# One core, 32 sequences through attention pooling, adapter, diffusion step and expert MLP: reordered opening, one product in plain fp32, and the slots of the second sequence's projection and the first one's mixing

## The chip, the cores and the metric

The kernel runs on one core of a Trainium2 chip. The metric is the device time of one execution in microseconds; shown is the median of three. The engines are named as in the profile: PE (TensorE), PEld (its weight loads), DVE (VectorE), ACT (ScalarE), POOL (GpSimd), SP (SyncE, which issues most DMAs).

## The reference

`x` is 32 sequences of 128 tokens by 512 features in fp32. Four layers follow one another, each added to `x`. Each sequence chooses its mask, its adapter and its expert.

```python
x = x + L0(x)
x = x + L1(x)
x = x + L2(x)
x = x + L3(x)
# L0, attention pooling:
attn_in = jnp.tanh(jnp.einsum('bsd,da->bsa', hidden, W1) + b1)
scores = jnp.einsum('bsa,a->bs', attn_in, v)
p = softmax(where(mask, scores[:, None, :], NEG_INF))
pooled = jnp.einsum('bjl,bld->bjd', p, hidden) / cnt[..., None]
# L1, adapter: Wd = down_w[profile_ids], and so on
z = relu(einsum('bsh,bhk->bsk', hidden, Wd) + bd)
y = hidden + einsum('bsk,bkh->bsh', z, Wu) + bu
out = (y - mu) * rsqrt(var + EPS) * g + b
# L2, diffusion: three-point stencils along both axes, and zR*y*(1-y)
# L3, MLP: 512 -> 2048 -> 384 shared and 128 of the chosen expert
h = gelu(einsum('bni,ih->bnh', x, W1) + b1)
shared_x = einsum('bnh,ho->bno', h, W2) + b2
expert_x = einsum('bnh,bhp->bnp', h, We[indices]) + be[indices]
```

## The kernel before, in words

The work is done in 16 pairs of sequences, 256 tokens each. For pair p the MLP (L3) runs in 16 slots t = 0 to 15, one for each block of 128 hidden features. A slot is `mlp_in(p, t)` (L956, 12 matmuls of 256 columns), then a piece of the front of the next pair, then `mlp_out(p, t-1)` (L973, 6 matmuls of 512 columns). The front is L0, L1 and L2 of pair s = p + 1; `front_piece(p, t)` (L1069) says which piece of it PE does in which slot, by the table `STEADY`, whose two numbers are the slots for sequence j = 0 and j = 1 of the pair. ACT, DVE and POOL follow the same table in their own `step` functions, and SP loads by the table `LOADS`. The order on each engine is thus written out by hand, and semaphores join the engines.

Most matmuls are made of fp32 operands split into two fp32r parts, `hi` and `lo`: three products (hi by hi, hi by lo, lo by hi) stand for one. ACT makes the hi part and DVE the lo part. Others are plain fp32 matmuls, which the profile shows as two instructions each.

The pieces of the front on PE, in the loop that runs pairs 2 to 14:

- slot 0: the inner product of the tokens with L0's `W1` (L1085, split, 12 matmuls). For it ACT splits the whole `xT` at the end of each pair (`split_xT`, L575) and DVE makes its lo part (L929); the split `W1` of L0 is made once, in pair 0 (ACT L617, DVE L889).
- slot 1: the scores (L984).
- slots 2 and 5 (`u`): the projection of sequence 0, then 1, by the adapter's down weights (`project`, L988, plain). Since (p D) W = p (D W), the down projection is made ahead of the pooling.
- slots 4 and 6 (`pt`): the transpose of the attention weights (L994).
- slots 5 and 7 (`pool`): the mixing of the projected tokens (`mix_projected`, L999) and the pooling itself (`split_product`, L1013 to L1017).
- slots 7 and 9 (`up`): the up projection; the rest of the table is the normalisation and L2. At slot 15 the result is turned (`turn_x3`, L1005).

SP loads the down weights of sequence 1 in slot 3 (`LOADS["down"]`, first number), into the one buffer `dw_sb`, which sequence 0's projection has just left. Ahead of that load, in the same slot, stand two loads of expert weights (L286), which wait for `mlp_out(p, 1)`, done in slot 2 (`load_experts`). PE waits for the down weights in `front_piece` (L1093).

The opening does the front of pair 0 with nothing beside it. SP loads L0's weights and `xT` in halves, then `x`, the adapters of both sequences and the MLP's weights in groups of two blocks (`load_shared` and `load_weights`, groups 0 to 7; 5 to 7 inside pair 0). ACT turns these groups into hi parts (`split_weights_hi`, L488 and L491), DVE into lo parts (L705, L710); in the opening and in pair 0 this is done block by block among the other work. POOL makes masks, two square roots, neighbour sums and the residual.

```python
STEADY = dict(split_x=(1, 3), u=(2, 5), pt=(4, 6), pool=(5, 7), up=(7, 9), norm=(8, 10), q=(9, 11), react=(11, 13),
LOADS = dict(down=(3, 6), lnb=(6, 9), up=(6, 9), ub=(8, 10), gain=(9, 11), shift=(9, 11), xT=7, x=14)
```

Of the kernel before, what the change touches and what calls it, by code (L numbers as in the profile page):

```python
# [13 lines left out]
P = 128  # L14
# [15 lines left out]
STEADY = dict(split_x=(1, 3), u=(2, 5), pt=(4, 6), pool=(5, 7), up=(7, 9), norm=(8, 10), q=(9, 11), react=(11, 13),  # L30
# [4 lines left out]
SPLIT_L0_AT = 6  # L35
# [26 lines left out]
def build(nc, x, xT, pt, prof, zXYR, expert, l0_w1, cols_src, dw, db, uw, ub, lng, lnb,  # L62
          w1, w2, b2, we, be, out):
    with ExitStack() as ctx:
# [13 lines left out]
        shapes = dict(w1=[P, DC, HID], w2e=[P, HC, W2C], l0_w1=[P, DC, P])  # L78
        with ExitStack() as loaded:
            w1_raw, w2e_raw, l0_w1_raw = (loaded.enter_context(nc.sbuf_tensor(f"{n}_raw", shape, F32))  # L80
                                                  for n, shape in shapes.items())
        w1_lo, w2e_lo, l0_w1_lo = (sb(f"{n}_lo", shape, F32R) for n, shape in shapes.items())
        w1_hi, w2e_hi, l0_w1_hi = (sb(f"{n}_hi", shapes[n], F32R) for n in ("w1", "w2e", "l0_w1"))
# [14 lines left out]

# [3 lines left out]
        xT_hi, xT_lo = (a[:, :].rearrange("p (c n) -> p c n", c=DC) for a in scratch)  # L102
# [98 lines left out]
        xT_hi_made, xT_lo_made = sem("xT_hi_made"), sem("xT_lo_made")  # L201
        l0_hi_made, l0_lo_made = sem("l0_hi_made"), sem("l0_lo_made")
# [18 lines left out]
        def _(sp):  # L221
# [103 lines left out]
            def opening():  # L325
                for h in range(2):
                    half_c, half_rows = slice(h * DC // 2, (h + 1) * DC // 2), slice(h * D // 2, (h + 1) * D // 2)
                    sp.dma_start(l0_w1_raw[:, half_c, :], l0_w1[half_rows, :].rearrange("(c p) n -> p c n", p=P)).then_inc(hid_in[h], 16)
                    sp.dma_start(xT_v[:, half_c, :], xT[half_rows, 0:TOK].rearrange("(c p) n -> p c n", p=P)).then_inc(hid_in[h], 16)
                load_x(0)  # L330
# [8 lines left out]
                es = [index(1, j) for j in range(2)]  # L339
                for j in range(2):  # L340
                    load_expert(0, j, es[j], w_in[0])
                load_norm_bias(e[0], 0, 0)
                load_up(e[0], 0, 0)
# [5 lines left out]
                load_gain(e[1], 1, 1)  # L349
                load_weights(1, es)  # L350
# [134 lines left out]
        def _(act):  # L485
# [89 lines left out]
            def split_xT(s):  # L575

                act.wait_ge(x3_made, 2 * s)
                act.wait_ge(xT_in, 16 * s)
                act.copy(xT_hi, xT_v).then_inc(xT_hi_made, 1)

            def opening():
                act.dma_start(idx[:, 0, :], prof).then_inc(idx_in, 16)
                act.dma_start(idx[:, 1, :], expert).then_inc(idx_in, 16)
                act.dma_start(cols[:, :], cols_src).then_inc(cols_in, 16)
                act.dma_start(pt_i, pt.rearrange("a n -> (a n)").partition_broadcast(P)).then_inc(pt_in, 16)
# [8 lines left out]
                copy_u(0, 0, u_of[0])  # L594
                split_weights_hi(0)
                copy_u(0, 1, u_of[1])
                for j in range(2):
                    copy_weights(0, j, at_of[j])
                for j in range(2):
                    plain_bottleneck(0, j, zT_of[j])  # L600
                split_weights_hi(1)
# [6 lines left out]
                split_weights_hi(3)  # L608

            def step(p, front):  # L610
                s = p + 1
                more = front and not (isinstance(s, int) and s == NPAIR - 1)
                first = isinstance(p, int) and p == 0
                for t in range(HC):
                    hidden(p, t)
                    if first and t == SPLIT_L0_AT:
                        act.copy(l0_w1_hi[:, :, :], l0_w1_raw[:, :, :]).then_inc(l0_hi_made, 1)  # L617
# [4 lines left out]
                    for j in range(2 if front else 0):  # L622
# [8 lines left out]
                        if t == STEADY["pool"][j] and first:  # L631
                            plain_bottleneck(s, j, zT_of[0])
                        if t == STEADY["pool"][j] and not first:
                            bottleneck(s, j)
# [3 lines left out]
                    if first and t + 4 < HC:  # L638
                        split_weights_hi(t + 4)
# [4 lines left out]
                if front:  # L644
                    split_turned(s, 0)
                if more:
                    split_xT(s + 1)
# [537 lines left out]
```

## Time and profile before

| | |
|---|---|
| median of three runs | 889.74 us (889.64 to 890.98) |
| the profiled execution, its own time | 891.44 us |
| its span, first to last instruction | 889.4 us |
| PE busy | 871.8 us, 98% |
| weight loads busy | 786.8 us, 88% |
| DVE busy | 627.7 us, 71% |
| ACT busy | 465.9 us, 52% |
| POOL busy | 105.6 us, 12% |
| DMA, mean over the span | 143 GB/s, 126.74 MB |

The profiled execution is 1.7 us above the median of the others, and 2.0 us of it lie outside the span. A "chain of waits" is the sequence of work followed back from the last instruction. "Busy" of PE counts the time in which at least one matmul is under way. Matmuls overlap: the distance between the starts of two following ones is what each costs, and not its own duration.

### The profile page before, as it was taken

How to read it: one execution, taken by the hardware profiler on the slowest of the kernel's cores; microseconds unless marked ns; L12 is line 12 of the kernel's file. 1: busy time of each engine (PE TensorE's matmuls, PEld its weight loads, DVE VectorE, ACT ScalarE, POOL GpSimd, SP SyncE). 2: the span in 40 equal slices, each digit the busy share in tenths (PEclk: the TensorE clock that was granted, in tenths of full speed). 3: DMA queues.
4: the chain of work that ended last, by engine and by line, in shares of the span. 5: the costliest groups of instructions: out<-in, count | busy, mean ns of one | idle time of the engine just before them, and what ended most of it. 6: DMA issues, size and time to landing. Idle time of an engine off the chain costs nothing.

```text
span 889.4 us, 18877 instructions
## 1 busy us (share of the span) xinstructions
PE 871.8 (98%) x5574; PEld 786.8 (88%) x5574; DVE 627.7 (71%) x1322; ACT 465.9 (52%) x1000; POOL 105.6 (12%) x144
## 2 busy tenths in 40 slices
PE   7898999999999999999999999999999999999998
PEld 5777899999998999999999999998989999999897
DVE  4979768577686867768587786857767686776721
ACT  2476555556455454645555554464555555554432
POOL 1111100111110011100111110011110111110100
PEclk9999999999999999999999999999999999999999
DMA  8976355453635536354453734546354453633300
GB/s 247 346 210 193 100 152 152 122 153 112 187 109 140 161 114 187 100 165 142 123 143 117 195 106 137 153 123 178 102 169 136 124 154 111 199 107 102 107 1 24
DMA packets 150550, 126.74 MB, mean 143 GB/s; under 512 B 17336, under 2 KB 118328, under 8 KB 150524
## 3 DMA queue, kind: packets, MB, share of 16 engines
q1 hardware_dynamic: 150088, 126.35, 48.2%
q8 instruction: 12, 0.20, 0.1%
q10 hardware_dynamic: 436, 0.08, 0.1%
q14 instruction: 14, 0.11, 0.0%
HBM read 102.26 MB, written 8.39 MB: 124 GB/s over the span
## 4 chain that ended last, share of the span: by engine, by line
PE 93%; DVE 4%; issue 1%; SPq 1%; ACT 0%; DMA 0%; DVEq 0%; ACTq 0%
PE h_ps L956 40%; PE acc L973 39%; PE turn L988 3%; PE sc L1085 2%; PE wide L1005 1%; PE sc L999 1%; PE wide L1013 1%; PE turn L1013 1%; PE turn L1005 1%; PE wide L1017 1%; PE wide L1015 1%; PE turn L1015 1%; PE turn L1017 1%; PE sc L984 1%; DVE w2e_lo L710 0%
## 5 line engine op out<-in xcount | busy, mean ns | idle before, releaser
L506 ACT ACTIVATE h_hi<-h_ps,cols 128x256 fp32r<-128x256 f32 x192 | 91.4, 476 | 297.0 <-PE h_ps L956 297.0
L748 DVE TENSOR_TENSOR h_lo<-h_ps,h_hi 128x256 fp32r<-128x256 f32 x256 | 108.1, 422 | 179.4 <-ACT h_ps L508 177.2
L973 PE MATMUL acc<-w2e_hi,h_hi 128*128 128x512 f32 x512 | 214.1, 418 | 4.8 <-DVE h_lo L748 4.6
L973 PE MATMUL acc<-w2e_lo,h_hi 128*128 128x512 f32 x512 | 201.2, 393 | 0.0
L973 PE MATMUL acc<-w2e_hi,h_lo 128*128 128x512 f32 x512 | 200.4, 391 | 0.0
L956 PEld LDWEIGHTS h_ps<-x3T_hi,w_hi 128*128 128x128 f32 x1024 | 155.6, 189 | 20.1 <-issue 0.3
L956 PE MATMUL h_ps<-x3T_lo,w_hi 128*128 128x256 f32 x1024 | 164.4, 283 | 0.0
L956 PE MATMUL h_ps<-x3T_hi,w_lo 128*128 128x256 f32 x1024 | 164.3, 283 | 0.0
L956 PE MATMUL h_ps<-x3T_hi,w_hi 128*128 128x256 f32 x1024 | 163.1, 282 | 0.1
L508 ACT ACTIVATE h_ps<-h_ps,cols 128x256 f32<-128x256 f32 x256 | 114.7, 448 | 55.6 <-PE h_ps L956 49.2
L956 PEld LDWEIGHTS h_ps<-x3T_lo,w_hi 128*128 128x128 f32 x1024 | 141.0, 191 | 0.0
L956 PEld LDWEIGHTS h_ps<-x3T_hi,w_lo 128*128 128x128 f32 x1024 | 140.8, 191 | 0.0
L973 PEld LDWEIGHTS acc<-w2e_hi,h_lo 128*128 128x128 f32 x512 | 96.2, 188 | 22.1
L973 PEld LDWEIGHTS acc<-w2e_hi,h_hi 128*128 128x128 f32 x512 | 96.8, 189 | 19.9 <-issue 5.4
L715 DVE TENSOR_TENSOR w2e_lo<-w2e_raw,w2e_hi 128x512 fp32r<-128x512 f32 x120 | 106.2, 885 | 6.5 <-ACT w2e_hi L499 6.4
L973 PEld LDWEIGHTS acc<-w2e_lo,h_hi 128*128 128x128 f32 x512 | 97.0, 189 | 13.0 <-issue 0.5
L499 ACT CAST w2e_hi<-w2e_raw 128x512 fp32r<-128x512 f32 x120 | 74.5, 621 | 0.0
L460 POOL TENSOR_TENSOR res<-x,b_sb 128x384 f32<-128x384 f32 x32 | 33.0, 1030 | 317.3 <-DMA out_x<-res 302.9
L446 POOL TENSOR_TENSOR rstd<-vpe,half 128x1 f32<-128x1 f32 x32 | 18.4, 574 | 338.6 <-DVE vpe L807 338.6
L450 POOL TENSOR_TENSOR ya<-xt 128x510 f32<-128x510 f32 x32 | 33.2, 1036 | 84.3 <-DVE xt L817 84.3
L720 DVE TENSOR_TENSOR scratch<-xt,scratch 128x512 fp32r<-128x512 f32 x28 | 26.8, 959 | 20.4 <-ACT scratch L527 20.4
L746 DVE CAST h_hi<-h_ps 128x256 fp32r<-128x256 f32 x64 | 26.9, 420 | 13.1 <-ACT h_ps L508 13.1
(151 smaller groups left out, 1026.0 us busy)
## 6 DMA issues: line engine op xcount, KB each, us to landing
w2e_raw<-in_we SPq DMA_DIRECT2D x256, 128.0 KB, 2.3
scratch<-xt SPq DMA_DIRECT2D x60, 224.0 KB, 3.4
xt<-in_x SPq DMA_DIRECT2D x16, 512.0 KB, 3.6
out_x<-res SPq DMA_DIRECT2D x32, 256.0 KB, 2.1
dw_sb<-in_dw SPq DMA_DIRECT2D x31, 256.0 KB, 4.1
lnb_sb<-in_lnb SPq DMA_DIRECT2D x31, 256.0 KB, 4.2
uw_sb<-in_uw SPq DMA_DIRECT2D x31, 256.0 KB, 4.2
ub_sb<-in_ub SPq DMA_DIRECT2D x31, 256.0 KB, 3.8
```

What stands on the lines that cost most here:

```text
L450: pool.tensor_tensor(ya[:, j, 1:D - 1], xt[:, j, 0:D - 2], xt[:, j, 2:D], ALU.add).then_inc(nb_made, 1)
L460: pool.tensor_tensor(res[:, j, 0:SH], x3[:, j, 0:SH], b2_sb[:, :], ALU.add).then_inc(res_made, 1)
L499: act.copy(experts_of(w2e_hi, c), experts_of(w2e_raw, c)).then_inc(e_hi_made, 1)
L506: act.activation(h_hi[:, t % 2, :], h_slot(t), ACT.Gelu, bias=b1_sb[:, t:t + 1]).then_inc(hi_by_act, 1)
L508: act.activation(h_slot(t), h_slot(t), ACT.Gelu, bias=b1_sb[:, t:t + 1]).then_inc(gelu_made, 1)
L715: dve.tensor_tensor(experts_of(w2e_lo, c), experts_of(w2e_raw, c), experts_of(w2e_hi, c).bitcast(F32), ALU.subtract).then_inc(e_lo_made, 1)
L720: dve.tensor_tensor(wide_lo[j], source, wide_hi[j].bitcast(F32), ALU.subtract).then_inc(wide_lo_made[j], 1)
L746: dve.tensor_copy(h_hi[:, t % 2, :], h_slot(t)).then_inc(hi_by_dve, 1)
L748: dve.tensor_tensor(h_lo[:, t % 2, :], h_slot(t), h_hi[:, t % 2, :].bitcast(F32), ALU.subtract).then_inc(h_lo_made, 1)
L956: last = pe.matmul(h_slot(t), w[:, c, t * P:(t + 1) * P], v[:, c, :], start=(c == 0 and i == 0), stop=(c == DC - 1 and i == 2))
L973: last = pe.matmul(acc[j][:, :], v[:, t % 2, j * P:(j + 1) * P], w[:, t, cols], start=(t == 0 and i == 0), stop=(t == HC - 1 and i == 2))
L988: last = pe.matmul(dst, xT_v[:, c, j * P:(j + 1) * P], adapter(2 * s + j)[0][:, c, :], start=(c == 0), stop=(c == DC - 1))
```

## The change

1. The inner product of slot 0 becomes plain fp32 in all pairs. The split of L0's `W1` (ACT L617, DVE L889) and that of `xT` (ACT L579, DVE L929) are gone.
2. `u` becomes (2, 4), and the mixing gets a slot of its own, `z` = (6, 7), where it was with the pooling in (5, 7). Sequence 1's projection thus follows sequence 0's transpose in slot 4, and sequence 0's mixing follows sequence 1's transpose in slot 6. ACT's and DVE's parts that belong to the mixing move with it. `LOADS` is as before.
3. The opening is reordered. ACT issues L0's weights and no longer `cols` and `pt`, which SP issues. SP issues `x` behind the down weights, and MLP group 0 behind the adapters. ACT splits the MLP's blocks 0 and 1 only after the attention weights and bottlenecks are done, and block 4 is split in the opening. DVE makes the lo part of block 0 around the turned result. One warming matmul fewer is made between the two halves.

```diff
-STEADY = dict(split_x=(1, 3), u=(2, 5), pt=(4, 6), pool=(5, 7), up=(7, 9), norm=(8, 10), q=(9, 11), react=(11, 13),
+STEADY = dict(split_x=(1, 3), u=(2, 4), pt=(4, 6), z=(6, 7), pool=(5, 7), up=(7, 9), norm=(8, 10), q=(9, 11), react=(11, 13),
...
-                    sp.dma_start(l0_w1_raw[:, half_c, :], l0_w1[half_rows, :].rearrange("(c p) n -> p c n", p=P)).then_inc(hid_in[h], 16)
                     sp.dma_start(xT_v[:, half_c, :], xT[half_rows, 0:TOK].rearrange("(c p) n -> p c n", p=P)).then_inc(hid_in[h], 16)
-                load_x(0)
+                sp.dma_start(pt_i, pt.rearrange("a n -> (a n)").partition_broadcast(P)).then_inc(pt_in, 16)
+                sp.dma_start(cols[:, :], cols_src).then_inc(cols_in, 16)
...
-                load_shared(0)
+                load_x(0)
...
+                load_weights(0, es)
                 load_weights(1, es)
...
-                copy_u(0, 0, u_of[0])
+                for j in range(2):
+                    copy_u(0, j, u_of[j])
+                for j in range(2):
+                    copy_weights(0, j, at_of[j])
+                for j in range(2):
+                    plain_bottleneck(0, j, zT_of[j])
                 split_weights_hi(0)
...
                 split_weights_hi(3)
+                split_weights_hi(4)
...
-                    if first and t == SPLIT_L0_AT:
-                        dve.wait_ge(l0_hi_made, 1)
-                        dve.wait_ge(hid_done, 2)
-                        dve.tensor_tensor(l0_w1_lo[:, :, :], l0_w1_raw[:, :, :], l0_w1_hi[:, :, :].bitcast(F32),
-                                          ALU.subtract).then_inc(l0_lo_made, 1)
...
-                    else:
-                        pe.wait_ge(xT_lo_made, p)
-                        pe.wait_ge(l0_lo_made, 1)
-                        for c in range(DC):
-                            for i, (w, v) in enumerate(((l0_w1_hi, xT_hi), (l0_w1_hi, xT_lo), (l0_w1_lo, xT_hi))):
-                                last = pe.matmul(sc[:, 0, :], w[:, c, :], v[:, c, :], start=(c == 0 and i == 0),
-                                                 stop=(c == DC - 1 and i == 2))
+                    pe.wait_ge(xT_in, 16 * s)
+                    for c in range(DC):
+                        last = pe.matmul(sc[:, 0, :], l0_w1_raw[:, c, :], xT_v[:, c, :], start=(c == 0),
+                                         stop=(c == DC - 1))
...
-                    if t == STEADY["pool"][j]:
+                for j in range(2):
+                    k = 2 * s + j
+                    if t == STEADY["z"][j]:
                         if j == 1:
                             pe.wait_ge(z_made, k)
                             need(pe, side_lo_made[0], 2 * (s - SPLIT_FROM) + 2)
                         mix_projected(s, j, zT_of[0])
+                    if t == STEADY["pool"][j]:
```

The order on PE in slot 4 of the loop over pairs 2 to 14, first before, from the last part of `mlp_in` (`h_ps`) through the transpose (`small<-ident,prob`) to `mlp_out` (`acc`):

```order
L956 MATMUL h_ps<-x3T_lo,w_hi 128x256 x4
L59 REGISTER_ALU
L993 REGISTER_ALU [waits at_made,side_lo_made1]
L994 MATMUL small<-ident,prob 128x128 [waits soft_made]
L967 REGISTER_ALU
L973 MATMUL acc<-w2e_hi,h_hi 128x512 [waits h_lo_made]
```

and now, where the projection (`turn<-dw_sb,xT_raw`) has come in between:

```order
L933 MATMUL h_ps<-x3T_lo,w_hi 128x256 x4
L58 REGISTER_ALU
L970 REGISTER_ALU [waits at_made,side_lo_made1]
L971 MATMUL small<-ident,prob 128x128 [waits soft_made]
L965 MATMUL turn<-dw_sb,xT_raw 128x128 [waits u_copied,x3T_lo_made,xT_in,dw_in1]
L965 MATMUL turn<-dw_sb,xT_raw 128x128 x3
L944 REGISTER_ALU
L950 MATMUL acc<-w2e_hi,h_hi 128x512 [waits h_lo_made]
```

The four matmuls of sequence 1's projection, with their wait for its down weights (`dw_in1`), have moved from slot 5 to slot 4, and `mlp_out` of slot 4 stands behind that wait.

The start of SP's queue in the opening, before (`l_w_raw` is L0's weight, `res` holds the second sequence's down weights):

```order
L328 DMA l_w_raw<-in_l_w 128x2x128
L329 DMA xT_raw<-in_xT 128x2x256
L328 DMA l_w_raw<-in_l_w 128x2x128
L329 DMA xT_raw<-in_xT 128x2x256
L230 DMA xt<-in_x 128x2x512
L223 TENSOR_LOAD idx [waits idx_in]
L223 ISA x2
L246 ISA
L246 DMA dw_sb<-in_dw 128x4x128
```

and now:

```order
L324 DMA xT_raw<-in_xT 128x2x256 x2
L325 DMA b_sb<-in_pt 128x32
L326 DMA cols<-in_cols 128x18
L219 TENSOR_LOAD idx [waits idx_in]
L219 ISA x2
L242 ISA
L242 DMA dw_sb<-in_dw 128x4x128
```

The wait for the indices now stands behind four DMAs, two of them small, and ahead of `x`; the indices' own DMAs are third and fourth on ACT's queue, where they were first and second.

ACT in the opening, before, from the first copy of a projection (`th<-turn`) to the copies of the attention weights (`prob`):

```order
L533 COPY th<-turn 128x128 [waits sc_done,u_done]
L488 CAST w_hi<-w_raw 128x4x128 [waits w_in0]
L491 CAST w2e_hi<-w2e_raw 128x640
L533 COPY th<-h_ps 128x128 [waits sc_done,u_done]
L538 COPY prob<-small 128x128 [waits pT_done]
L538 COPY prob<-h_ps 128x128 [waits pT_done]
```

and now:

```order
L528 COPY th<-turn 128x128 [waits sc_done,u_done]
L528 COPY th<-h_ps 128x128 [waits sc_done,u_done]
L533 COPY prob<-small 128x128 [waits pT_done]
L533 COPY prob<-h_ps 128x128 [waits pT_done]
L557 ACTIVATE th<-sc,db_sb 128x128 [waits db_in0,zT_done]
L557 ACTIVATE th<-acc,db_sb 128x128 [waits db_in1,zT_done]
L483 CAST w_hi<-w_raw 128x4x128 [waits w_in0]
```

The split of MLP block 0, with its wait for weight group 0, has moved behind both copies and both bottlenecks.

## Rows read from the trace of the kernel before

**Rows 1.** Windows of one whole pair: length, busy of PE, PEld, DVE, ACT, POOL, clock, DMA.
```profile
255.50:308.66 53.16, 53.16 (x345) 48.42 (x344) 38.65 (x82) 28.65 (x62) 6.42 (x8) 1.00 0.49 142
```
**Rows 2.** Chain of waits: start, length, what; inner product plain (pair 0) and split.
```profile
37.76 1.73 PE sc L1078 x8
...
257.09 1.48 PE sc L1085 x12
```
**Rows 3.** Timeline of PE, slots 4 and 5: start, duration, line, what, shape, count.
```profile
269.67 0.27 PE L994 MATMUL small<-ident,prob 128*128 128x128 f32 x1
269.70 0.48 PE L973 MATMUL acc<-w2e_hi,h_hi 128*128 128x512 f32 x1
270.02 0.39 PE L973 MATMUL acc<-w2e_lo,h_hi 128*128 128x512 f32 x1
...
273.53 1.06 PE L988 MATMUL turn<-dw_sb,xT_raw 128*128 128x128 f32 x8
...
274.34 0.48 PE L973 MATMUL acc<-w2e_hi,h_hi 128*128 128x512 f32 x1
```
**Rows 4.** Down weights of two pairs: SP's issues, their landings in that order, PE's transpose.
```profile
266.83 0.37 SPq L246 DMA_DIRECT2D dw_sb<-in_dw  x1
...
426.30 0.37 SPq L246 DMA_DIRECT2D dw_sb<-in_dw  x1
...
DMA to landing us min/median/max: 2.9/2.9/2.9
...
DMA to landing us min/median/max: 2.7/2.7/2.7
...
429.12 0.27 PE L994 MATMUL small<-ident,prob 128*128 128x128 f32 x1
```
**Rows 5.** Down weights in the opening: SP's issue, its landing, the projection on PE.
```profile
4.27 0.39 SPq L246 DMA_DIRECT2D dw_sb<-in_dw  x1
...
DMA to landing us min/median/max: 6.6/6.6/6.6
...
11.03 1.05 PE L988 MATMUL turn<-dw_sb,xT_raw 128*128 128x128 f32 x8
```
**Rows 6.** The same in pair 1: issue, landing, PE's transpose of slot 4.
```profile
107.41 0.37 SPq L246 DMA_DIRECT2D dw_sb<-in_dw  x1
...
DMA to landing us min/median/max: 4.8/4.8/4.8
...
110.21 0.27 PE L994 MATMUL small<-ident,prob 128*128 128x128 f32 x1
```
**Rows 7.** The same in pair 0: issue, landing, PE's transpose of slot 4.
```profile
47.73 0.37 SPq L246 DMA_DIRECT2D dw_sb<-in_dw  x1
...
DMA to landing us min/median/max: 5.1/5.1/5.1
...
52.28 0.27 PE L994 MATMUL small<-ident,prob 128*128 128x128 f32 x1
```
**Rows 8.** Opening: timelines of PE, ACT and DVE, and a window (columns as in rows 1).
```profile
14.08 0.30 PE L994 MATMUL small<-ident,prob 128*128 128x128 f32 x1 [1.10 <-DVE prob L783]
...
14.92 0.62 ACT L488 CAST w_hi<-w_raw 128x512 fp32r<-128x512 f32 x1 [1.69 <-DMA w2e_raw<-in_we]
...
11.29 0.42 DVE L769 TENSOR_TENSOR prob<-sc,prob 128x256 f32<-128x256 f32 x1 [1.54 <-PE sc L984]
...
16.90:20.20 3.30, 3.30 (x8) 1.75 (x7) 0.81 (x2) 1.25 (x4) 0.00 (x0) 0.50 1.06 353
```
**Rows 9.** DVE in slot 6 of pair 0, and the rest of pair 0 as a window.
```profile
61.82 0.69 DVE L889 TENSOR_TENSOR l_w_lo<-l_w_raw,l_w_hi 128x512 fp32r<-128x512 f32 x1 [2.97 <-ACT l_w_hi L617]
...
60.30:89.40 29.10, 26.03 (x154) 21.94 (x152) 26.97 (x49) 19.54 (x40) 3.55 (x4) 1.00 0.57 163
```
**Rows 10.** DMA in windows ahead of the down weights of pair 0: last columns share and GB/s.
```profile
16.00:40.00 24.00, 19.96 (x108) 14.85 (x109) 19.40 (x34) 9.81 (x20) 3.61 (x4) 0.93 1.08 343
40.00:53.00 13.00, 11.49 (x76) 10.32 (x75) 11.09 (x27) 9.85 (x20) 3.71 (x4) 1.00 1.01 301
```

More of the change, by code:

```diff
@@ L335, in opening @@
                 load_down(e[1], 1, 1)
-                load_shared(0)
+                load_x(0)
+                load_norm_bias(e[0], 0, 0)
+                load_up(e[0], 0, 0)
                 for j in range(2):
                     load_down_bias(e[j], j, j)
[L339 to L343, printed above, removed]
                 load_norm_bias(e[1], 1, 1)
@@ L349, in opening @@
                 load_gain(e[1], 1, 1)
+                es = [index(1, j) for j in range(2)]
+                load_weights(0, es)
                 load_weights(1, es)
@@ L608, in opening @@
                 split_weights_hi(3)
+                split_weights_hi(4)
             def step(p, front):
                 s = p + 1
-                more = front and not (isinstance(s, int) and s == NPAIR - 1)
                 first = isinstance(p, int) and p == 0
@@ L630, in step @@
                                 round_weights(s, j)
-                        if t == STEADY["pool"][j] and first:
+                        if t == STEADY["z"][j] and first:
                             plain_bottleneck(s, j, zT_of[0])
+                        if t == STEADY["z"][j] and not first:
+                            bottleneck(s, j)
                         if t == STEADY["pool"][j] and not first:
-                            bottleneck(s, j)
                             split_up(s, j)
@@ L637, in step @@
                             reaction(s, j)
-                    if first and t + 4 < HC:
+                    if first and 0 < t and t + 4 < HC:
                         split_weights_hi(t + 4)
@@ L643, in step @@
                             split_experts_hi(p + ahead, c)
[L644 to L647, printed above, removed]
-                if front:
-                    split_turned(s, 1)
+                for j in range(2 if front else 0):
+                    split_turned(s, j)
             opening()
@@ L872, in opening @@
                                              ALU.mult, ALU.add).then_inc(x3_made, 1)
-                for j in range(2):
-                    split_turned(0, j)
+                split_turned(0, 0)
+                split_w1_lo(0)
+                split_turned(0, 1)
+                split_w2_lo(0)
                 for w in (1, 2):
@@ L880, in step @@
                 s = p + 1
-                more = front and not (isinstance(s, int) and s == NPAIR - 1)
                 first = isinstance(p, int) and p == 0
@@ L908, in step @@
                         if t == STEADY["pool"][j] and not first:
+                            split_wide_lo(adapter(k)[1], j, 2 * (s - SPLIT_FROM) + 2)
+                        if t == STEADY["z"][j] and not first:
                             split_side_lo(zT_of[0], j, 2 * (s - SPLIT_FROM) + 2)
-                            split_wide_lo(adapter(k)[1], j, 2 * (s - SPLIT_FROM) + 2)
                         if t == STEADY["norm"][j]:
@@ L926, in step @@
                     split_turned(s, j)
-                if more:
-                    dve.wait_ge(xT_hi_made, s)
-                    dve.tensor_tensor(xT_lo, xT_v, xT_hi.bitcast(F32), ALU.subtract).then_inc(xT_lo_made, 1)
             opening()
```

36 lines of the change are left out of this document (10 added, 26 removed).

## The prediction, made before the change was run

> **What bounds the kernel now.** First the window of one whole pair: PE is busy for all of its 53.16 us at the full clock (1.00 of 2.4 GHz), DVE for 38.65 and ACT for 28.65 [rows 1]. The reader is to see that between pairs 1 and 15 the only currency is PE's own time: what DVE or ACT are spared there is worth nothing, and each 0.1 us put on PE's queue, as work or as wait, is paid once per pair. Second, the chain of waits gives the inner product in both forms, since pair 0 has it plain already [rows 2]. Third, PE's timeline of the slots that are rebuilt [rows 3], beside SP's issues of the down weights and their landings [rows 4 to 7], since the projection that moves waits for them. Last the opening and pair 0, where PE does wait [rows 8, 9], and what the DMA engines do meanwhile [rows 10]. The sum is made against the profiled execution's own 891.4 us, which stands 1.7 us above the median of the runs shown, 889.7; what I forecast as a difference I put on the median.
>
> **Inner product in plain fp32: +3.5 us.** Split, its 12 matmuls take 1.48 us of PE; plain, its 8 instructions take 1.73 us [rows 2]. Both are distances on a PE without idle time, so the difference, 0.25 us, is on the path. It falls due in the 14 pairs 1 to 14 (pair 0 has it plain, pair 15 has no front): 14 x 0.25 = 3.5 us. The splits of xT on ACT and DVE that go in return lie beside a full PE [rows 1] and give nothing.
>
> The row says that plain costs 1.17 times three split products. The Trainium skill (FP8 and Floating Point Precision, TensorE Precision Notes) says that true fp32 takes four passes where the split takes three here, which speaks against the change more strongly: 4/3 of 1.48 is 1.97, and the sum would hold 6.9 us in place of 3.5. The row decides, because it is the same operation in the same kernel.
>
> **Fewer changes between fp32r and fp32: 0.** A gain would need a toll at the change. The transpose costs 0.03 us to the next start, and the matmul behind it lasts 0.48 where the next lasts 0.39: 0.12 us for one plain instruction. The projection costs 273.53 to 274.34, that is 0.81, and the same 0.09: 0.90 for eight, 0.11 each [rows 3]. One alone and eight together have the same price, so putting the projection behind a transpose, and one mixing behind the other, saves 0.01 us each. I take nothing. The mixing's later slot leaves one slot in place of two between it and the up projection of sequence 0. ACT and DVE have some 2.8 us for it and need two short ACT operations and one DVE one, so I cost it at nothing; if that cover went, it would be some tenths per pair.
>
> **The wait for the down weights, 13 pairs: +2.0 us.** This is the term that the difference in code hides. Sequence 1's projection moves from slot 5 to slot 4, and the load that feeds it does not move: SP issues it in slot 3 behind two expert loads that wait for an `mlp_out` of PE. It is thus tied to PE's progress, and no earlier start makes up for it. In one pair it is issued at 266.83 and lands 2.9 us later, 269.73, in another at 426.30, landing at 429.00 [rows 4]. PE gets there, behind the transpose, at 269.70 [rows 3] and 429.15 [rows 4]. From a landing to the first matmul that waits for it the opening shows 4.27 + 6.6 = 10.87 to 11.03, 0.16 us [rows 5]. So the projection would start at 269.89 and 429.16, where it could at 269.70 and 429.15: waits of 0.19 and 0.01 us. Behind it stand `mlp_out` of slot 4 and everything else on PE. I take 0.15, nearer to the first, 13 pairs (2 to 14), 2.0 us; the bounds are 0 and 0.3 each, 0 and 4 us. Nothing excludes zero: a load 0.2 us quicker hides all of it. Before, a whole slot and 3.8 us lay between landing and use (269.73 to 273.53).
>
> **The same in pair 1: +2.1 us.** There the load took 4.8 us, 107.41 to 112.21, against a transpose at 110.21 [rows 6]: 112.21 + 0.16 less 110.21 + 0.03 is 2.1 us. It was hidden in slot 5 and is not in slot 4. The nearest row is the pair's own, so I take 2.1; if the slowness was chance, it is 0.2, and that is the other end.
>
> **Opening and pair 0: -1.6 us, where the parts promise 6.** In the opening ACT waits 1.69 us for MLP weights and starts its two casts, of which the first takes 0.62, at 14.92, while the transposes of 14.08 wait to be copied; the copies come after the casts, some 1.8 us late. Behind this pause the clock falls to 0.50 (1.2 GHz) from 16.9 to 20.2, which doubles what lies in it: 1.6 us. DVE waits 1.54 us at 11.29 for the first scores, and xT now comes without small loads ahead of it [rows 8]. Together 5.0 us earlier at the start of pair 0. But the DMA engines are full all the time from 16 to 53 us (share 1.08 and 1.01, 343 and 301 GB/s) [rows 10], and the same bytes, `x`, adapters, seven weight groups, stand ahead of the down weights that pair 0's slot 4 now asks for. They landed at 47.73 + 5.1 = 52.83, PE was there at 52.28 [rows 7] and would now be there at 47.3. SP starts its loads later than before, as it waits for indices that are no longer first. I put the landing between 50.5 and 54, and take 52.0. Then the projection runs from 52.16 to 53.05, `mlp_out` starts 0.7 us later than right behind the transpose of 52.28, as before, and the 1.1 us of mixing and projection that no longer stand in slot 5 leave PE 0.4 to 0.5 us ahead. So the opening's gain is spent in one wait for a load. From slot 6 on pair 0 is DVE's (26.97 of 29.10 us, PE 26.03), and it begins there 2.97 us late, for L0's split weights: an ACT cast and 0.69 us of DVE, both gone [rows 9], 1.1 us. 0.5 + 1.1 = 1.6 us. Block 0's lo part, 0.7 us of DVE moved to the start of pair 0, is covered by the wait in slot 4; without this wait it would cost that. The bounds are a gain of 6 us, if the down weights come in time, and a loss of 0.4 with a landing at 54.
>
> **Sum:** 3.5 + 2.0 + 2.1 - 1.6 = +6.0 us, 891.4 to 897.4 in the profiled form, on the median 889.7 + 6.0 = **895.7 us**.
>
> **Rivals.**
> 1. *The opening's gain survives* (faster). The mechanism is the landing of pair 0's down weights: at 48 us or before, all 6 us are kept, and what brings that about, loads that go faster, takes 0.2 us from the others too. Then 3.5 + 0 + 0.2 - 6.0 = -2.3: 887.4 us. For it speaks that the engines moved 301 GB/s from 40 to 53 us and 343 before that, so they can do more in the second stretch; against it that even 343 there would bring the landing forward by 1.6 us only [rows 10]. Chance 0.09.
> 2. *It survives, but PE waits in each pair.* 3.5 + 2.0 + 0.2 to 2.1 - 6.0 = -0.3 to +1.6: some 890.5 us. Chance 0.14.
> 3. *All loads come in time but pair 0's:* 3.5 + 0 + 0.2 - 1.6 = +2.1: 891.8 us. For it speaks the pair at 426 with its 0.01 us [rows 4]. Chance 0.12.
> 4. *Longer waits.* The wait in pair 0, 4.7 us of idle PE, lowers the clock, as idle PE did ahead of 16.9 [rows 8], and the work behind it pays up to 1.6 us; or the steady wait is 0.3: up to 4 in place of 2. +6.0 + 1.6 + 2.0 = +9.6: 899.3 us. Chance 0.13. The Trainium skill (TensorE: Matmul & The Clock Gate, HAM oscillation) says that waits between bursts of matmuls put the clock back to its lower level; the trace agrees at 16.9.
>
> That the change does not do what it says is excluded by the order of PE's queue.
>
> **How the numbers follow.** The forecast as it stands has the chance 0.52. A measurement of this kernel can tell about 0.2% from no change, 1.8 us, so "same" is 888.0 to 891.5. Faster is rival 1, 0.09. Same is rival 2 and a third of rival 3, 0.14 + 0.04 = 0.18. Slower has the forecast, rival 4 and the rest of rival 3, 0.52 + 0.13 + 0.08 = 0.73. The range must leave out no more than 2 in 10: rival 1, half of rival 2 and what lies above rival 4's own time, 0.09 + 0.07 + 0.04, so 890.3 to 899.3.
>
> **What would show it.** Right: in the profile after, the group of the inner product at 1.73 us per pair and pairs of 53.16 + 0.25 + the wait; idle time of PE before the projection in slot 4, put down to the DMA of `dw_sb`, over 3 us in pair 0, some 2 in pair 1 and 0.1 to 0.2 in the others; landings near 52 in pair 0 though pair 0 starts some 5 us earlier. Wrong: no idle time there at all, or whole pairs shorter than 53.4 us, which would mean a toll between the matmul kinds that I could not see; or a pair 0 that ends over 3 us earlier than before.

## The result, and the profile after it

The changed kernel takes 900.8 us in the median of four runs (899.83 to 902.26); beside them the kernel before took 890.24 (four runs, 889.64 to 890.98). The ratio is 1.0112, 95% interval 1.0098 to 1.0127. By the ratio the change costs 10.0 us, and by the difference of the two medians 10.6; below I use the ratio. I had forecast 895.7 in a range of 890.3 to 899.3, so the time lies above the range. The profiled execution took 900.26 us, its span 898.2 against 889.4 before, and these 8.8 us are what the traces can share out. They are less than the 10.6 because the execution profiled before was 1.2 us above the 890.24 and the one after 0.5 below the 900.8.

PE is busy for 878.8 us now. First windows of the trace of after (columns as in rows 1): the opening, pair 0, pair 1, one steady pair, and pairs 2 to 14 together.

```profile
0.00:33.18 33.18, 25.52 (x133) 20.01 (x133) 21.89 (x60) 10.99 (x24) 6.11 (x20) 0.96 0.89 270
33.18:99.56 66.38, 58.73 (x339) 51.01 (x338) 52.64 (x97) 39.18 (x77) 6.50 (x8) 0.94 0.68 209
99.56:153.02 53.46, 53.46 (x342) 48.46 (x340) 37.25 (x81) 27.81 (x61) 6.27 (x8) 1.00 0.46 135
260.20:313.67 53.47, 53.47 (x341) 48.45 (x340) 38.17 (x81) 27.80 (x61) 6.43 (x8) 1.00 0.46 139
153.02:848.93 695.91, 695.32 (x4421) 629.83 (x4420) 494.85 (x1041) 361.96 (x793) 83.14 (x104) 1.00 0.47 137
```

The same stretches of the kernel before, where one steady pair is [rows 1]:

```profile
0.00:36.10 36.10, 26.60 (x135) 20.29 (x135) 23.34 (x61) 10.68 (x24) 6.12 (x20) 0.95 0.94 287
36.10:95.92 59.82, 55.25 (x336) 48.04 (x337) 51.73 (x97) 40.44 (x79) 7.26 (x8) 1.00 0.70 209
95.92:149.20 53.28, 53.28 (x345) 48.39 (x344) 37.93 (x82) 28.65 (x62) 6.30 (x8) 1.00 0.47 136
149.20:840.14 690.94, 690.94 (x4474) 629.30 (x4473) 501.35 (x1054) 371.63 (x805) 83.08 (x104) 1.00 0.47 138
```

Read them as a subtraction: the opening is 2.9 us shorter, pair 0 is 6.6 longer, pair 1 0.2, pairs 2 to 14 together 5.0; that is 8.8. Most of the loss is thus in one pair of sixteen. The third column from the right, the granted clock, names the first suspect: 0.94 in that pair. PE's timeline in slot 4 of pair 0 shows the other:

```profile
49.96 0.27 PE L971 MATMUL small<-ident,prob 128*128 128x128 f32 x1
54.59 2.08 PE L965 MATMUL turn<-dw_sb,xT_raw 128*128 128x128 f32 x8 [4.36 <-DMA dw_sb<-in_dw]
56.32 0.77 PE L950 MATMUL acc<-w2e_hi,h_hi 128*128 128x512 f32 x1
```

The transpose of [rows 7] now stands at 49.96 instead of 52.28, and behind it PE is idle for 4.36 us until the down weights land. The projection then takes 2.08 us where [rows 3] had 1.06, and the `mlp_out` matmul 0.77 where it had 0.48: windows give the clock.

```profile
30.40:37.20 6.80, 6.07 (x26) 5.80 (x27) 6.17 (x10) 4.60 (x7) 0.00 (x0) 0.50 1.05 338
...
54.59:57.70 3.11, 3.11 (x11) 2.87 (x12) 0.00 (x0) 1.00 (x3) 0.00 (x0) 0.50 0.91 298
```

It is at 0.50 (1.2 GHz) behind the wait, and also from 30.4 to 37.2, where PE has been idle twice at the end of the opening, for 2.24 and 0.84 us:

```profile
28.96 0.65 PE L982 MATMUL turn<-ident,x 128*128 128x128 f32 x4 [2.24 <-DVE x L854]
...
31.13 1.12 PE L982 MATMUL wide<-ident,x 128*128 128x128 f32 x4 [0.84 <-DVE x L854]
```

The load's own rows, SP's issue and the landing, to be set beside [rows 7]:

```profile
48.85 0.37 SPq L242 DMA_DIRECT2D dw_sb<-in_dw  x1
...
DMA to landing us min/median/max: 5.7/5.7/5.7
```

Issued at 48.85 (before 47.73), landed at 54.55 (before 52.83): 1.7 us later, while PE asks 2.3 us earlier. SP is late by its own queue: ahead of this load the profile shows it waiting 2.7 us for the indices now, and in neither kernel more than 0.4 us for PE. Its first down weights go out at 6.39, where they went at 4.27 [rows 5], and its last load of the opening goes out 1.4 us later too. That load before, then after:

```profile
37.54 0.48 SPq L371 DMA_DIRECT2D b_sb<-in_b  x1
```
```profile
38.90 0.57 SPq L366 DMA_DIRECT2D b_sb<-in_b  x1
```

In the steady pairs the inner product has the duration in the chain of waits that pair 0's had before [rows 2], and some pairs wait for their down weights. The chain and PE's timeline:

```profile
261.80 1.73 PE sc L1054 x8
```
```profile
703.11 0.71 PE L965 MATMUL turn<-dw_sb,xT_raw 128*128 128x128 f32 x4 [0.30 <-DMA dw_sb<-in_dw]
```

The waits are uneven. From one inner product to the next, pairs 2 to 13 take between 53.37 and 53.94 us; five of them are within 0.1 us of the 53.34 that e7 below shows without any wait, and four (53.81, 53.70, 53.69 and 53.94) carry most of the loss.

### The profile page after: what moved, and what is told of

It is laid out like the page before. It is cut to its first block, busy times and chain, and to the rows that moved or that the text cites. A ratio compares the mean times of both kernels' runs of the same rounds, so it can differ in the third digit from the quotient of the medians.

```text
span 898.2 us, 18703 instructions
## 1 busy us (share of the span) xinstructions
PE 878.8 (98%) x5516; PEld 790.1 (88%) x5516; DVE 620.0 (69%) x1307; ACT 454.4 (51%) x985; POOL 104.8 (12%) x144
## 4 chain that ended last, share of the span: by engine, by line
PE 89%; SPq 5%; DMA 2%; DVE 2%; issue 1%; ACT 0%; ACTq 0%; POOL 0%; DVEq 0%
PE h_ps L933 38%; PE acc L950 37%; PE turn L965 3%; PE sc L1054 3%; DMA dw_sb<-in_dw 2%; SPq L282 2%; PE sc L976 1%; PE wide L990 1%; PE wide L992 1%; PE wide L982 1%; PE turn L982 1%; PE turn L990 1%; PE turn L992 1%; PE wide L994 1%; PE turn L994 1%
## 5 line engine op out<-in xcount | busy, mean ns | idle before, releaser
L933 PE MATMUL h_ps<-x3T_hi,w_hi 128*128 128x256 f32 x1024 | 166.5, 285 | 0.0
```

The source lines that it names most:

```text
L933: last = pe.matmul(h_slot(t), w[:, c, t * P:(t + 1) * P], v[:, c, :], start=(c == 0 and i == 0), stop=(c == DC - 1 and i == 2))
```

## The experiments

Each was timed in five rounds beside the kernel before, whose medians were 891.5 (e1 to e4), 891.2 (e5 to e8), 891.5 (e9 to e11) and 891.6 (e12). I compare by the ratios, with their 95% intervals in brackets. My theory after the result: the parts cost little alone, and the loss is an interaction of the opening with the slot of the projection, through one late load. The rival: each part costs what it costs, in sum.

**e1: the inner product alone.** The kernel before with this edit, and without the splits of `xT` and of the layer's weights:

```diff
-                        pe.wait_ge(xT_lo_made, p)
-                        pe.wait_ge(l0_lo_made, 1)
...
-                            for i, (w, v) in enumerate(((l0_w1_hi, xT_hi), (l0_w1_hi, xT_lo), (l0_w1_lo, xT_hi))):
+                        last = pe.matmul(sc[:, 0, :], l0_w1_raw[:, c, :], xT_v[:, c, :], start=(c == 0),
```

> The kernel before with one part of the change alone: the inner product in plain fp32, without the splits of xT and of the layer's weights; slots and opening as before. First theory (the size of the product decides, as rows 2 said): 0.25 us more in each of 14 pairs, nothing gained from the split weights that go in pair 0, so 890.2 + 3.5 = 893.7. Second theory (my forecast's other term was right, and the 2.97 us on VectorE were on the path): 893.7 - 1.1 = 892.6. Third (four passes at full price): 890.2 + 6.9 = 897.1.

Ratio 1.0032 [1.0020, 1.0044], +2.9 us. Windows of pair 0 and of a steady pair:

```profile
34.98:95.03 60.05, 55.42 (x336) 48.08 (x337) 50.76 (x96) 39.28 (x77) 6.36 (x8) 1.00 0.72 217
255.11:308.47 53.36, 53.36 (x341) 48.41 (x340) 38.03 (x81) 27.83 (x61) 6.44 (x8) 1.00 0.48 141
```

A steady pair is 0.20 longer than [rows 1], pair 0 0.23. The times cannot part the first theory (+3.5) from the second (+2.4); pair 0 can, since it had the plain product already and only lost the split weights: it is no shorter. PE's three waits in its slots 11 to 14 are 0.43, 1.72 and 0.91 us, as they were before. The 2.97 us that DVE had waited for the split weights [rows 9] were not on the path. Four passes at full price (+6.9) are excluded.

**e2: the slots alone.**

```diff
-STEADY = dict(split_x=(1, 3), u=(2, 5), pt=(4, 6), pool=(5, 7), ...
+STEADY = dict(split_x=(1, 3), u=(2, 4), pt=(4, 6), z=(6, 7), pool=(5, 7), ...
```

> The kernel before with the slots alone: sequence 1's projection in slot 4, its mixing order as in the change; opening and inner product as before. Theory (the wait for the down weights is what slots cost): about 0.15 us in a pair as in the changed kernel's trace, 2.0 to 2.4 in all, and in pair 0 a wait of about 0.5 because the weights land near 52.8 and the projection stands ready at 52.3: 890.2 + 2.7 = 892.9, TensorE idle before line L965's or its counterpart's matmul by a DMA of dw_sb. Rival (the slot is short, but the wait is made good by a shorter slot 5): within 0.5 of 890.2.

Ratio 1.0024 [1.0015, 1.0032], +2.1 us. In slot 4 of pair 0:

```profile
53.02 1.16 PE L990 MATMUL turn<-dw_sb,xT_raw 128*128 128x128 f32 x8 [0.45 <-DMA dw_sb<-in_dw]
```

The wait is 0.45 us, near the 0.5 expected from the landing of [rows 7] with PE at its old pace, and the clock stays up.

**e3: the opening alone** (DMA order, ACT, DVE and PE of the opening as in the change).

> The kernel before with the reordered opening alone. First theory (the opening's gain is eaten in pair 0 even without the slots): pair 0 starts near 33.2 instead of 36.1 (2.9 earlier), slot 0 is 1.9 longer for the lowered clock, and in slot 5 the projection waits about 1.5 for down weights that land at 54.5, so pair 1 starts near 95.9 to 96.5 and the time is 890.2 to 891. Second theory (the slots made the whole loss, the opening alone keeps its gain): 887.3, pair 1 starting at 93.0. Third (clock lowered over more of pair 0): 892 to 893.

Ratio 0.9985 [0.9976, 0.9993], -1.3 us: the opening alone is a small gain. On the base of 890.2 this is 888.9, between the first theory's 890.2 to 891 and the second's 887.3. The opening is 3.1 us shorter, pair 0 2.8 longer. First the window of pair 0, then PE's timeline in slot 3:

```profile
33.02:95.60 62.58, 56.91 (x337) 49.34 (x337) 53.66 (x98) 40.50 (x79) 6.90 (x8) 0.97 0.75 225
```
```profile
47.12 0.47 PE L974 MATMUL acc<-w2e_hi,h_hi 128*128 128x512 f32 x1 [2.31 <-DVE h_lo L749]
```

I had it eaten by a lowered clock in slot 0 and a wait in slot 5. What ate it was slot 3: PE waits 2.31 us for `h_lo`, and behind that the clock is at 0.50 from 47.9 to 51.3. Both my first and my second theory missed the place.

**e4: opening and slots together**, that is, the changed kernel with the split product.

> The changed kernel with the split inner product put back, so the opening and the slots as changed. If the terms add, 900.8 - 3.5 = 897.3. If the opening and the slots together make more than the sum of each alone, this run minus 890.2 is more than e2 and e3 added: by the theory that the projection in slot 4 stands a slot closer to a late landing, 4.4 us of wait and 1.6 us at the lowered clock belong to neither alone, and pair 1 starts near 99.5 here. Rival: the sum of e2 and e3 gives it.

Ratio 1.0069 [1.0057, 1.0081], +6.1 us, where e2 and e3 add up to +0.8. The interaction is 5.3 us, and its rows are those of the changed kernel:

```profile
54.30 2.08 PE L991 MATMUL turn<-dw_sb,xT_raw 128*128 128x128 f32 x8 [4.83 <-DMA dw_sb<-in_dw]
```

The rival, a plain sum, falls. By the ratios e4 is 3.8 us below the changed kernel (3.5 expected, 2.9 by e1), and its pair 1 starts at 100.00 (99.5 expected). With the product's 2.9 this makes 9.0 of the 10.0 us, within the intervals.

**e5: one number of the change put back**, `u=(2, 4)` to `u=(2, 5)`.

> The changed kernel with one number put back: sequence 1's projection in slot 5 instead of 4 (mixing order, opening and plain product as changed). Theory (the loss in pair 0 is the projection standing a slot too near to late down weights): they land near 54.5 and the projection now stands ready near 53.0, so the wait falls from 4.4 to at most 1.5 us and the clock stays up after it; the steady pairs lose their waits, about 1.5 to 2.0 in all. The time is that of the parts alone, 1.0032 times 0.9985 = 1.0017 of before, 892 to 893.5. Rival (the pair's other moves, the mixing order, cost): it stays above 1.004 of before.

Ratio 1.0042 [1.0029, 1.0055]: 6.2 us of the 10.0 are gone, though the mixing order is kept. The wait of pair 0 for its down weights is 0.17 us:

```profile
54.76 1.16 PE L965 MATMUL turn<-dw_sb,xT_raw 128*128 128x128 f32 x8 [0.17 <-DMA dw_sb<-in_dw]
```

It is shorter than the 1.5 I wrote, because PE has waited 2.06 us in slot 3 already, and the ratio is higher than the 1.0017 of the parts: in its trace the clock was at 0.50 from 29.9 to 33.3, at the end of the opening, and again from 47.0 to 50.4, behind slot 3's wait. By its time e5 does not refute the rival, whose mark was 1.004. The pairs do: each of e5's is 53.38 us, against e1's 53.36, so the mixing order costs some 0.02 us in a pair.

**e6: PE kept busy in the wait.** This adds 18 products of which nothing is used.

```diff
+                        if j == 1 and isinstance(p, int) and p == 0:
+                            pe.wait_ge(u_copied, k)
+                            for _ in range(18):
+                                pe.matmul(u_of[0], vrep[:, :], vrep[:, :], start=True, stop=True)
                         pe.wait_ge(dw_in[j], 16 * (s + 1))
```

> The changed kernel with 18 products of 128 columns (4.0 us at 0.223 each, results thrown away) in pair 0's slot 4 ahead of the wait for the down weights, so that TensorE is busy where it stood idle for 4.4 us. Theory (1.6 us of the loss is the clock at its lower level from 54.3 to 57.7 after that idle time): the wait ends at the same instant, the clock stays up, and pair 1 starts 1.5 to 1.7 us earlier, about 97.9 against 99.56; ratio to before 1.0112 - 0.0018 = 1.0094. Rival (the clock falls whatever the engine does there, or the time was only the wait's): no difference to the changed kernel, 1.011.

Ratio 1.0123 [1.0101, 1.0144]. The interval holds the changed kernel's 1.0112 and not my 1.0094, so as a time the expectation failed; the six runs scatter from 899.0 to 905.2. The mechanism is in the trace all the same, PE's timeline and then a window:

```profile
51.59 4.18 PE L1065 MATMUL turn<-vrep 128*128 128x128 f32 x36
55.79 1.16 PE L965 MATMUL turn<-dw_sb,xT_raw 128*128 128x128 f32 x8
...
58.17 0.63 PE L933 MATMUL h_ps<-x3T_hi,w_hi 128*128 128x256 f32 x4
```
```profile
55.79:58.90 3.11, 3.11 (x21) 2.85 (x22) 0.00 (x0) 1.41 (x3) 0.00 (x0) 1.00 1.01 333
```

From the projection's start to the next `mlp_in` lie 2.38 us at a clock of 1.00, where the changed kernel took 3.83 (54.59 to 58.42), of which 3.11 at 0.50. The lowered clock costs 1.45 us there. The added products did not delay the projection: SP issued the load at 50.03, it landed 5.7 us later, at 55.73, and the projection starts at 55.79. So the clock fell in the changed kernel and in e4 behind an idle PE (4.36 and 4.83 us), and did not fall here, where PE was busy. In this profiled execution pair 1 starts at 99.31, only 0.25 us ahead of the changed kernel's, because pair 0 started 1.34 later: what is spared here is within what the opening varies by. That the whole kernel gains it is not shown.

**e7: the load moved, nothing on PE.** The down weights of sequence 1 go ahead of the expert loads, in pair 0 ahead of slot 0's shared weights:

```diff
+                    down_at = 0 if first else LOADS["down"][0]
+                    if front and t == down_at:
+                        sp.wait_ge(u_done, 2 * s + 1)
+                        load_down(e1, 1, 2 * s + 1)
                     if experts_at(t, LOAD_EXPERTS):
```

> The changed kernel with one load moved in SyncE's queue: the down weights of sequence 1 ahead of the expert weights in slot 3 of each pair, and in pair 0 ahead of the shared weights of slot 0, as soon as the buffer is free. Nothing on TensorE moves. Theory (the late landing is the whole interaction): issued near 43.4 they land by 49.5, so pair 0's wait of 4.4 and the 1.6 at the lowered clock go, and the steady waits of 1.4 to 2.2 too: 900.8 - 7.4 = 893.4, ratio 1.003 to 1.005. Rival (the queue is full, so what is moved ahead makes the weights behind it late): a new wait for the shared weights in pair 0 takes back 2 us or more.

Ratio 1.0017 [1.0008, 1.0026], better than the 1.003 to 1.005 expected: 8.5 of the 10.0 us are gone with one load per pair in another place of the queue. Windows of pair 0, of pair 1, and of pairs 2 to 14:

```profile
32.33:93.54 61.21, 55.41 (x337) 48.09 (x338) 52.84 (x97) 39.18 (x77) 6.51 (x8) 1.00 0.76 230
93.54:146.89 53.35, 53.35 (x341) 48.42 (x340) 37.23 (x81) 27.81 (x61) 6.26 (x8) 1.00 0.48 136
...
146.89:840.31 693.42, 693.42 (x4421) 629.21 (x4420) 494.72 (x1041) 361.50 (x793) 83.14 (x104) 1.00 0.49 137
```

Pair 0 is 5.2 us shorter than in the changed kernel and pairs 2 to 14 together 2.5; pair 0's load is issued at 42.80 and lands 3.6 us later. The opening is 0.85 us shorter in this trace (32.33 against 33.18), though the edit does not touch it, so up to that much of the 8.5 may be scatter. Inside pair 0, counted from one `mlp_in` to the next, slot 4 is 5.31 us shorter (4.58 against 9.89). Slot 0 is 1.84 shorter, since the clock is not lowered there, and slot 3 is 2.00 longer by its wait for `h_lo`, which takes that back. The rival, that the loads behind would be late in its place, did not come about: PE's remaining waits here are for `h_lo`, 2.26 us in slot 3 and 0.50 in slot 4.

**e8: a version that keeps the opening's gain.** The kernel before with the new opening, e7's load, and two moves on ACT, shown against the changed kernel's lines:

```diff
-                split_weights_hi(0)
-                split_weights_hi(1)
                 act.wait_ge(tab, TAB_OPS)
                 reaction(0, 0)
+                split_weights_hi(0)
                 reaction(0, 1)
+                split_weights_hi(1)
...
-                    if first and 0 < t and t + 4 < HC:
+                    if first and t != 1 and 0 < t and t + 4 < HC:
+                        if t == 2:
+                            split_weights_hi(5)
                         split_weights_hi(t + 4)
```

> A version meant to beat both: the kernel before (split product, its slots) with the reordered opening, the early load of the down weights as in e7, on ScalarE the two reactions of the opening ahead of the casts of weight blocks 0 and 1, and in pair 0 the cast of block 5 behind slot 2's activation instead of ahead of it. Theory: e3's 890.0 keeps only half of the opening's 3 us because of a 2.3 us wait in slot 3 (gelu of slot 2 behind a cast of 1.3), 1.4 us at the lowered clock after it, a 0.8 us wait for down weights and 1.2 in the opening; with these gone, 3 to 4 us less than e3, ratio 0.994 to 0.996 of before. Rival (pair 0 is bound by its weight loads at 330 GB/s, so whatever is gained earlier is lost at the next late load): no better than e3, 0.998.

Ratio 0.9964 [0.9951, 0.9976], 888.0 us, faster than both kernels; the interval reaches the 0.994 to 0.996 expected. Pair 0 starts at 31.67 and lasts 60.79 us at a clock of 1.00. Slot 3's wait went from 2.31 to 1.18, and in the opening the reactions no longer stand behind a wait for MLP weights. ACT there, first in the changed kernel, then in e8:

```profile
23.50 0.62 ACT L483 CAST w_hi<-w_raw 128x512 fp32r<-128x512 f32 x1 [8.08 <-DMA w2e_raw<-in_we]
...
25.80 1.51 ACT L563 ACTIVATE x<-xt,qb,nzr 128x512 f32<-128x512 f32 x2
```
```profile
22.43 0.81 ACT L572 ACTIVATE x<-xt,qb,nzr 128x512 f32<-128x512 f32 x1 [6.65 <-DVE xt L825]
```

**e9: the changed kernel with all three repairs.**

> The changed kernel with the early load of e7 and e8's two moves on ScalarE (the opening's reactions ahead of the casts of blocks 0 and 1; in pair 0 the cast of block 5 behind slot 2's activation). Theory: what e8 gained over e3 besides the down weights comes from these moves, so they take about 2 us off e7's 892.4: ratio to before 0.9990 to 1.0000; pair 0 starts near 31.7, pair 1 near 92.5. Rival (the gains of e8 came from its slots or its split product): no change to e7, 1.0017.

Ratio 0.9985 [0.9977, 0.9994], 890.1 us: 2.9 us less than e7, and just below the kernel before. In its profiled execution the clock was at 0.51 from 11.3 to 18.2, so pair 0 starts at 34.06 and not at 31.7, and my starts failed; pair 0 lasts 59.86 us. With the load and the order on ACT put right, the change no longer costs time. But it stays 2.1 us behind e8 by the ratios (0.9985 against 0.9964), which has the split product and the old slots: the plain product is a loss of its own, 2.9 us in e1.

**e10: the repairs without the new opening** (e7's load and the move of block 5's cast, on the kernel before).

> The kernel before, its opening included, with the early load of the down weights and the cast of block 5 behind slot 2's activation. It tells what of e8's 0.9964 the reordered opening gives. Theory (the opening gives its 3 us once nothing in pair 0 takes them back): pair 0 starts at 36.1 as before, the 1.5 us wait in slot 3 shrinks, and the ratio is 0.9985 to 1.0000, so 2 to 3 us of e8's gain are the opening's. Rival (the opening was worth nothing, the moves everything): 0.9964 here too.

Ratio 0.9989 [0.9980, 0.9999], -1.0 us. PE's wait in slot 3, 1.51 us before, is gone from its trace. The other 2.2 us of e8's gain are the opening's, with its reactions moved.

**e11: DVE relieved in pair 0.** In e8 DVE is busy for 27.35 us of the 28 between 60 and 88, and PE waits for it three times. Blocks 9 to 15 are split one slot earlier, and five expert subtractions leave pair 0's slots:

```diff
-                    if first and t + 3 < HC:
-                        split_w1_lo(t + 3)
-                        split_w2_lo(t + 3)
+                    for w in ((t + 3 + (t > 5),) if t != 5 else (8, 9)) if first else ():
...
+                if first:
+                    for c in (0, 1):
+                        split_experts_lo(1, c)
```

> e8 with less on VectorE between 60 and 88 us of pair 0, where e8's trace shows it without idle time and TensorE waiting 0.4, 1.7 and 0.9 us in slots 11 to 14: one weight block is split a slot earlier (into VectorE's 3.0 us of idle time at 55.4), and the five subtractions of pair 1's expert weights (0.63 each) go to the end of pair 0 and to pair 1's slots 0 and 1. Theory (the 3.1 us of waits are VectorE's backlog, and 4.6 us of work leave it): 2 to 3 us less than e8, ratio 0.993 to 0.994. Rival (the waits come from the order within a slot, as the removal of the 0.69 us subtraction of the layer's weights gained nothing in the changed kernel): within 0.5 us of e8, or a new wait in pair 1's slot 0 or 1.

Ratio 0.9967 [0.9954, 0.9980], no better than e8. The expectation failed as a time, and both theories have a part in it. PE's waits behind slot 4, in e8 and in e11:

```profile
74.35 0.47 PE L981 MATMUL acc<-w2e_hi,h_hi 128*128 128x512 f32 x1 [0.43 <-DVE h_lo L756]
79.13 0.47 PE L981 MATMUL acc<-w2e_hi,h_hi 128*128 128x512 f32 x1 [1.73 <-DVE h_lo L756]
85.91 0.47 PE L981 MATMUL acc<-w2e_hi,h_hi 128*128 128x512 f32 x1 [0.91 <-DVE h_lo L756]
```
```profile
78.93 0.47 PE L990 MATMUL acc<-w2e_hi,h_hi 128*128 128x512 f32 x1 [1.13 <-DVE h_lo L758]
93.87 0.47 PE L1102 MATMUL sc<-scratch,l_w_hi 128*128 128x256 f32 x2 [1.16 <-DVE scratch L946]
104.80 0.47 PE L990 MATMUL acc<-w2e_hi,h_hi 128*128 128x512 f32 x1 [0.87 <-DVE h_lo L758]
```

3.1 us of waits in pair 0 became 1.1, and 2.0 came due in pair 1, where the work went; slot 4 waits 1.7 (0.7 in e8).

**e12: two of the five, to places where DVE is free.**

> e8 with the two subtractions of pair 1's expert weights that VectorE made in slots 12 and 14 of pair 0 moved to slots 0 and 2 of pair 1, in the place of two that move on to slots 3 to 5; nothing else of e11. Theory from e11's trace (slots 11 to 14 of pair 0 were 2.4 us shorter with VectorE relieved, and what it lost it lost by the places in slot 4 and in pair 1's slots 0 to 3 to which the work went): slots 12 to 14 of pair 0 are 0.6 to 1.3 us shorter than e8's, pair 1 stays at 53.3, ratio 0.995 to 0.9965 of before. Rival (whatever leaves pair 0 comes due in pair 1): pair 1 is longer by as much, 0.9964 or above.

Ratio 0.9959 [0.9946, 0.9973], 888.1 us; e8's 0.9964 lies inside. PE's timeline shows 0.6 us:

```profile
83.19 0.47 PE L983 MATMUL acc<-w2e_hi,h_hi 128*128 128x512 f32 x1 [1.74 <-DVE h_lo L756]
89.37 0.47 PE L983 MATMUL acc<-w2e_hi,h_hi 128*128 128x512 f32 x1 [0.30 <-DVE h_lo L756]
```

The last of the three waits fell from 0.91 to 0.30, and pair 1 stayed at 53.28. The 1.74 us in slot 12 did not move, so the subtraction of that slot was not what it waited for. In slot 4 PE waits 1.88 us in this execution, where it waited 0.70 in e8's; no run tells why. e8 and e12 are equal as far as these runs tell.

## Why the prediction was wrong

The sign was right, the sum was 4.0 us short of the 10.0, and the time fell above the range. By its own terms, against the spans:

| term | forecast | by the traces |
|---|---|---|
| inner product, 14 pairs | +3.5 | +2.6 (e7's windows against before's: 2.48 in 13 pairs, 0.07 in pair 1); +2.9 by e1's time |
| wait for down weights, pairs 2 to 14 | +2.0 | +2.5 (695.91 - 693.42) |
| the same in pair 1 | +2.1 | +0.1 (53.46 - 53.35) |
| opening and pair 0 | -1.6 | +3.6 (99.56 against 95.92) |
| sum | +6.0 | +8.8 |

The errors partly cancel: the 2.0 us that pair 1 did not cost hide as much of the 5.2 us missing in the last term.

1. *Inner product.* The mechanism and nearly the size held; 0.19 to 0.21 us per pair instead of 0.25. In e1 the first two slots are 0.23 longer, and 0.04 of it comes back in slot 3. Counted by starts, only 0.05 of the 0.23 lie in the product (1.54 against 1.49), and 0.18 in the first group of `mlp_in` behind it (0.66 to the next start against 0.48). That is twice the 0.09 that I read behind the plain products of 128 columns [rows 3], so it goes with the columns, like a tail of the last plain instruction; that it is no toll for the change of kind is argued, not shown. By the four passes of the Trainium skill (FP8 and Floating Point Precision, TensorE Precision Notes) the estimate was 6.9 us; the measurement decides against it, since 6.9 lie outside e1's interval.
2. *The steady wait.* Right in place and, as a sum, nearly in size, and e7 shows it to be the load's place in SP's queue: with the load ahead of the expert weights all 13 pairs are free of it. The 0.1 to 0.2 us in each pair that I named as the sign did not come: four of pairs 2 to 13 are 0.35 to 0.60 us longer than in e7, the others 0.03 to 0.15.
3. *Pair 1.* Taken from one slow load, 4.8 us [rows 6]. In the changed kernel this load took 2.8. One sample of one load was no basis for 2.1 us; the other end, 0.2, would have been right.
4. *Opening and pair 0* is the step that failed, by 5.2 us. PE stands waiting for the down weights of slot 4, so what happened ahead of this wait does not count, as the forecast itself said. From the landing on, four pieces make up the error:
   - The landing, 2.4 us: I took 52.0 from 50.5 to 54; it was 54.55, outside my bounds, and the projection started at 54.59 instead of 52.16. I had reasoned from bytes moved, and named SP's later start without giving it a price. SP issued the load 1.1 us later than before, and it took 5.7 us on its way instead of 5.1. e5 and e7 show that this landing with slot 4 makes the loss.
   - The clock, 1.45 us (e6): I gave its fall behind the idle time to a rival with 0.13 and left it out of the sum. It fell. The Trainium skill (TensorE: Matmul & The Clock Gate, HAM oscillation) has waits between bursts as the cause, and the trace agrees: the busy PE of e6 kept 1.00 over the same stretch.
   - L0's split weights: 1.1 us forecast, 0 measured. e1 shows it, and so do the waits of the changed kernel in slots 11 to 14, 0.43, 1.72 and 0.90 against 0.42, 1.73 and 0.91 before. I read a busy DVE as a backlog carried from slot 6. e11 shows that work taken out of these slots does shorten them, so it is the load of these slots themselves.
   - The mixing of sequence 0, 0.2 us: I took it out of slot 5 and did not put it into slot 6, which is 3.16 us long now and was 2.92.

   Two more steps missed and cost nothing, because the wait covers them:
   - The opening's own gain: 5.0 promised, 2.9 in the windows. At the first stencil product 4.8 were there (22.03 against 26.81). I counted what the late MLP weights no longer hold up at 14.92 [rows 8], not where the same wait went: ahead of the reactions, 8.08 us of ACT up to 23.50. That took 1.2 us on the path to the turned x3: the distance from the first stencil product to its first transpose is 6.93 us, 22.03 to 28.96, in the changed kernel, 5.69 in e8, 22.38 to 28.07. The last transposes took 0.6 more at the lowered clock, 2.05 us from 31.13 to 33.18 against 1.43 before.
   - Slot 3's wait, 1.5 us before, I had left out. It took up most of what slot 0's lower clock had cost (0.25 left), and it is what bound e3.
5. *The bounds.* The range ended at rival 4's own time, 899.3. Of that rival the lowered clock came, the longer steady waits (4 in place of 2) for a quarter. Landing and clock are not independent: both get worse by the same late load. I gave the landing bounds of its own, the clock a rival of its own, and cut the range where neither was joined to the other.

## What to carry to other kernels

A use moved earlier and a start moved earlier add up against the same transfer: price the two edits together, at the worst end of the landing, and add the clock that the idle PE loses. When a wait is taken from one place of an engine's queue, follow the same releaser to the next instruction that needs it. And before giving up an edit, move the load: here the place of one load per pair in the queue was worth some 8 us of a 10.0 us loss.

## What the runs showed of the hardware

- A stretch or two at the lower clock go with the difference between runs of one kernel. Of e12's five runs four took 887.6 to 888.4 us, with mean clocks of 0.998 to 1.000, and one 891.6, with 0.996. The slowest is the one that was profiled, and in its trace the clock is at 0.50 in two windows:

```profile
14.30:17.70 3.40, 3.40 (x8) 1.78 (x7) 0.69 (x1) 0.73 (x2) 0.00 (x0) 0.50 1.01 309
51.80:55.20 3.40, 3.40 (x13) 2.92 (x12) 2.52 (x5) 0.01 (x1) 0.00 (x0) 0.50 0.98 207
```

- How long PE was idle did not by itself decide whether the clock fell. In slot 3 of pair 0 it waited 2.31 us in e3 and 2.06 in e5, and the clock was at 0.50 from 47.9 and from 47.0; after 2.26 us in the same place it stayed at 1.00 in e6 and in e7.
- The same load of 256 KB took 5.7 us from issue to landing in pair 0, with the DMA engines busy all the time (a share of 1.00 from 49.96 to 54.59), 3.6 when it was issued 6.0 us earlier (e7, at 42.8, with a share of 0.85 until it landed), and 2.8 in pair 1, whose mean share was 0.46.
